# Row maxima of the attention scores: five heads of a block by bf16 copies and three straight from PSUM, in place of four and four

### What does this kernel compute?

```python
def _sparse_attention(z, row, col, bias, Wq, bq, Wk, bk, Wv, bv, Wo, bo):
    q = (z @ Wq + bq).reshape(L, H, D)          # L=1024, H=8, D=64
    k = (z @ Wk + bk).reshape(L, H, D)
    v = (z @ Wv + bv).reshape(L, H, D)
    scale = 1.0 / jnp.sqrt(jnp.asarray(D, z.dtype))
    scores = jnp.einsum('ehd,ehd->eh', q[row], k[col]) * scale + bias
    m = jax.ops.segment_max(scores, row, num_segments=L)
    p = jnp.exp(scores - m[row])
    ssum = jax.ops.segment_sum(p, row, num_segments=L)
    alpha = p / ssum[row]
    out = jax.ops.segment_sum(alpha[:, :, None] * v[col], row, num_segments=L)
    return out.reshape(L, C) @ Wo + bo
```

### Which lines change?

Heads 1, 3, 5, 6 and 7 of a block (HELD) now take the way over the mask matmuls and ScalarE's copies, and heads 0, 2 and 4 (DIRECT) the direct one; head 6 changes sides. The tree runs over five copies in place of four. Its results go to columns of a small buffer and are put into `cmax` by two copies at the end of the stage. The waits for banks, masks and buffers follow the new sides, and the buffer of `iota_n` moves behind the longer copies.

```diff
--- before.py
+++ after.py
@@ -57,6 +57,8 @@
 SEL_AHEAD = 4
 DVE_HEADS = 7
 NROW = 4
+HELD = (1, 3, 5, 6, 7)
+DIRECT = tuple(h for h in range(H) if h not in HELD)
 OT_LAG = 2
 
 
@@ -162,10 +164,10 @@
         kvst = PR[:, :].rearrange("p (s w) -> p s w", s=2)
         kvst_v = kvst[:, :, C:KVW].rearrange("p s (h e) -> p s h e", e=DV)
         mask = PR[:, 0:N].bitcast(bf16).rearrange("p (s w) -> p s w", s=2)
-        held = [rows.bitcast(bf16).rearrange("p (k n) -> p k n", k=H // 2)
-                for rows in (trf[:, N:N + 2048], PV[:, 0:2048])]
+        held = [rows.bitcast(bf16).rearrange("p (k n) -> p k n", k=len(HELD))
+                for rows in (trf[:, N:N + len(HELD) * N // 2], PV[:, 0:len(HELD) * N // 2])]
         masked = [PR[:, N:2 * N], W[:, 2:4, :].rearrange("p s c -> p (s c)")]
-        odd_max = cmax[:, :, :].rearrange("p b (k two) -> p b k two", two=2)[:, :, :, 1]
+        held_max = small[:, 16:24, 0:len(HELD)]
         ohd = [PR[:, 0:2048].bitcast(bf16).rearrange("p (j n) -> p j n", j=GT),
                W[:, 0:4, :].rearrange("p s c -> p (s c)").bitcast(bf16).rearrange("p (j n) -> p j n", j=GT)]
         prod = PR[:, 0:2048].rearrange("p (j c) -> p j c", j=GT)
@@ -173,7 +175,7 @@
         z2 = [PR[:, 0:2048].rearrange("p (b c) -> p b c", c=C), PV[:, 0:2048].rearrange("p (b c) -> p b c", c=C)]
         pv = [PV[:, 0:GT * VW].rearrange("p (j c) -> p j c", j=GT),
               trf[:, N:N + GT * VW].rearrange("p (j c) -> p j c", j=GT)]
-        iota_n = trf[:, N + GT * VW:N + GT * VW + P]
+        iota_n = trf[:, N + len(HELD) * N // 2:N + len(HELD) * N // 2 + P]
         selw = W[:, 0:4, :].rearrange("p s (j n) -> p s j n", j=GT)
         selt = TR[:, 0, :].rearrange("p (s j n) -> p s j n", s=2, j=GT)
         sel = [selt[:, i, :, :] for i in range(2)] + [selw[:, i, :, :] for i in range(4)]
@@ -196,6 +198,16 @@
         code_rows = inv_degree[:, :].bitcast(bf16).rearrange("p (s n) -> p s n", s=NROW)
         sums_ps = ps[:, 4:6, 0:HW]
         shift_ps = ps[:, 7, 0:GT * H]
+
+        def held_until(m):
+
+            return sum(1 for i in range(m + 1) if i % H in HELD)
+
+        def freed_by(m):
+
+            old = m - 4
+            n = held_until(old)
+            return n if old % H in HELD else old + 1 - n
 
         def dve_heads(g, j):
 
@@ -555,7 +567,7 @@
             pool.sem_inc(pool_go, 1)
             for g in range(2, NGATHER):
                 gather(g)
-            pool.wait_ge(even_max, NB * H // 2)
+            pool.wait_ge(even_max, NB * len(DIRECT))
             for g in range(NG):
                 if NGATHER <= g + 3 < NG:
                     gather(g + 3)
@@ -691,7 +703,7 @@
 
             def mask_block(b):
                 if b >= 2:
-                    act.wait_ge(even_max, (H // 2) * (b - 1))
+                    act.wait_ge(even_max, len(DIRECT) * (b - 1))
                 nc.scalar.activation(mask[:, b % 2, :], CT[:, b, :], ACT.Relu, bias=big[:, :],
                                      scale=NEG).then_inc(mask_made, 1)
 
@@ -706,11 +718,11 @@
                     mask_block(b + 1)
                 if b >= 2:
                     act.wait_ge(odd_found, b - 1)
-                for h in range(1, H, 2):
+                for k, h in enumerate(HELD):
                     m = b * H + h
                     act.wait_ge(pair_scores, m + 1)
                     bank = 2 * (m % 4)
-                    nc.scalar.copy(held[b % 2][:, h // 2, :],
+                    nc.scalar.copy(held[b % 2][:, k, :],
                                    ps[:, bank:bank + 2, :].rearrange("p a c -> p (a c)")).then_inc(odd_held, 1)
 
             nc.scalar.activation(warm[:, :], big[:, :], ACT.Exp, scale=0.0)
@@ -1071,23 +1083,23 @@
 
             def even_heads(b):
                 dve.wait_ge(mask_made, b + 1)
-                for h in range(0, H, 2):
-                    m = b * H + h
+                for i, h in enumerate(DIRECT):
+                    m, n = b * H + h, b * len(DIRECT) + i
                     dve.wait_ge(pair_scores, m + 1)
-                    if m >= 4:
-                        dve.wait_ge(even_max, m // 2 - 1)
-                    bank, at = 2 * (m % 4), m // 2 % 2
+                    if n >= 2:
+                        dve.wait_ge(even_max, n - 1)
+                    bank, at = 2 * (m % 4), n % 2
                     vec.tensor_tensor_reduce(out=masked[at],
                                              in0=ps[:, bank:bank + 2, :].rearrange("p a c -> p (a c)"),
                                              in1=mask[:, b % 2, :], scale=1.0, scalar=4 * NEG, op0=ALU.subtract,
                                              op1=ALU.max, accum_out=cmax[:, b, h:h + 1]).then_inc(even_max, 1)
 
             def odd_heads(b):
-                dve.wait_ge(odd_held, (H // 2) * (b + 1))
+                dve.wait_ge(odd_held, len(HELD) * (b + 1))
                 part_max = held[b % 2]
                 for n in (512, 256, 128, 64):
                     link(vec.tensor_tensor(part_max[:, :, 0:n], part_max[:, :, 0:n], part_max[:, :, n:2 * n], ALU.max))
-                vec.tensor_reduce(odd_max[:, b, :], part_max[:, :, 0:64], AX.X, ALU.max).then_inc(odd_found, 1)
+                vec.tensor_reduce(held_max[:, b, :], part_max[:, :, 0:64], AX.X, ALU.max).then_inc(odd_found, 1)
 
             for g in range(SEL_AHEAD):
                 selectors(g)
@@ -1098,9 +1110,11 @@
                 if b == NB // 2:
                     row_selectors(0)
                     row_selectors(1)
-            dve.wait_ge(even_max, NB * H // 2)
+            dve.wait_ge(even_max, NB * len(DIRECT))
             odd_heads(NB - 1)
             dve.wait_ge(odd_found, NB)
+            link(vec.tensor_copy(cmax[:, :, 1:6:2], held_max[:, :, 0:3]))
+            link(vec.tensor_copy(cmax[:, :, 6:8], held_max[:, :, 3:5]))
 
             dve.wait_ge(bmax_out, 1)
             vec.scalar_tensor_tensor(shift[:, :, :], cmax[:, :, :], -1.0,
@@ -1429,22 +1443,22 @@
             for b in range(NB):
                 for h in range(H):
                     m = b * H + h
-                    bank, odd = 2 * (m % 4), h % 2
+                    bank, odd, kept = 2 * (m % 4), h % 2, h in HELD
                     if m >= 4:
-                        pe.wait_ge(odd_held if odd else even_max, m // 2 - 1)
+                        pe.wait_ge(odd_held if (m - 4) % H in HELD else even_max, freed_by(m))
                     if m == 3:
                         pe.wait_ge(codes_made, 1)
-                    if odd:
+                    if kept:
                         pe.wait_ge(mask_made, b + 1)
                     for half in range(2):
                         cols = slice(half * HALF, (half + 1) * HALF)
                         last = mm(ps[:, bank + half, :], QT[odd][:, h // 2, b * P:(b + 1) * P], KTr[:, h // 2, cols],
-                                  start=True, stop=not odd)
-                        if odd:
+                                  start=True, stop=not kept)
+                        if kept:
                             last = mm(ps[:, bank + half, :], ident_n[:, :], mask[:, b % 2, cols], start=False, stop=True)
                     last.then_inc(pair_scores, 1)
-            pe.wait_ge(odd_held, NB * H // 2)
-            pe.wait_ge(even_max, NB * H // 2)
+            pe.wait_ge(odd_held, NB * len(HELD))
+            pe.wait_ge(even_max, NB * len(DIRECT))
             pe.wait_ge(q_split, NB)
```

### What did one profiled run look like?

One profiled execution on the slowest core, in us unless ns is written; L12 is line 12 of the kernel. 1 busy time (PEld: TensorE's weight loads), 2 busy tenths in 40 slices (PEclk: granted clock), 3 DMA queues, 4 the chain that ended last, 5 costly groups with the idle time before them and its releaser, 6 DMA issues.

```text
span 1428.8 us, 19158 instructions
## 1 busy us (share of the span) xinstructions
PE 1246.0 (87%) x4768; PEld 679.2 (48%) x4768; DVE 1002.4 (70%) x1649; ACT 694.9 (49%) x2322; POOL 653.7 (46%) x717
## 2 busy tenths in 40 slices
PE   3599666665587999999999999799999999998997
PEld 2445222221232666776776776444444444443443
DVE  7525799996789999999999999577220154124067
ACT  2204466664464999999999999522100100110010
POOL 5777777777042788888888887000000000000030
PEclk7799799998788999999999999999999999999999
DMA  9813011111032899999999999700101002000001
GB/s 324 252 64 108 7 13 13 10 8 8 7 134 71 302 341 336 348 334 345 343 352 333 358 341 328 259 30 0 59 12 48 0 0 74 0 0 0 0 15 45
DMA packets 116473, 200.93 MB, mean 141 GB/s; under 512 B 53536, under 2 KB 62496, under 8 KB 116128
## 3 DMA queue, kind: packets, MB, share of 16 engines
q0 software_dynamic: 47360, 145.06, 28.6%
q1 hardware_dynamic: 69024, 54.84, 13.5%
HBM read 184.44 MB, written 15.41 MB: 140 GB/s over the span
## 4 chain that ended last, share of the span: by engine, by line
PE 60%; POOL 17%; issue 9%; DVE 8%; DMA 3%; ACT 2%; DVEq 1%; SPq 0%; ACTq 0%; POOLq 0%
POOL records L509 17%; PE ps L1490 13%; PE ps L1560 12%; PE ps L1464 10%; PE ps L1535 4%; PE ps L1575 4%; PE ps L1573 4%; PE ps L1549 4%; DVE score L1028 2%; PE ps L1524 2%; PE ps L1587 2%; PE ps L1585 2%; DMA records<-PV,row_i 2%; PE ps L1441 1%; ACT PV L686 1%
## 5 line engine op out<-in xcount | busy, mean ns | idle before, releaser
L509 POOL DMA_INDIRECT records<-PV,row_i x256 | 265.7, 1038 | 91.4 <-issue 89.6
L569 POOL TENSOR_TENSOR Xw<-Xw,VECw 128x512 f32<-128x512 f32 x8 | 11.4, 1456 | 481.4 <-PE ps L1575 481.4
L1464 PE MATMUL ps<-W,ohT 128*128 x816 | 190.0, 383 | 8.4 <-DVE PR L1023 5.7
L1560 PE MATMUL ps<-CT,Xw 128*128 128x512 f32 x384 | 168.4, 601 | 2.3 <-DVE Xw L901 2.3
L530 POOL DMA_INDIRECT KV<-kv_table,dst_i x136 | 132.7, 976 | 75.4 <-PE ps L1444 38.5
L1028 DVE TENSOR_REDUCE score<-PR 128x32 f32<-128x2048 f32 x68 | 154.7, 2274 | 0.0
L583 ACT ACTIVATE std<-var_e 128x1 f32<-128x1 f32 (+2 forms) x35 | 7.1, 204 | 249.4 <-DVE var_e L879 249.4
L1407 PE MATMUL ps<-PR,oh_b 128*128 128x512 bf16 x272 | 72.2, 412 | 57.9 <-DVE PR L986 30.1
L1464 PEld LDWEIGHTS ps<-W,ohT 128*128 128x128 bf16 x816 | 77.8, 98 | 90.3 <-issue 13.6
L1560 PEld LDWEIGHTS ps<-CT,Xw 128*128 128x128 f32 x384 | 74.0, 193 | 95.8 <-issue 92.5
L644 ACT ACTIVATE TR<-iota_c,recs 128x128 bf16<-128x128 int16 x272 | 87.3, 390 | 43.3 <-DMA recs<-records 34.6
(11 more groups left out here) (273 smaller groups left out, 2337.7 us busy)
## 6 DMA issues: line engine op xcount, KB each, us to landing
inv_degree<-codes SPq DMA_DIRECT2D x68, 128.0 KB, 4.9
W<-weights_t SPq DMA_DIRECT2D x6, 1024.0 KB, 6.5
kv_table<-PR SPq DMA_DIRECT2D x8, 516.0 KB, 2.9
Xw<-in_x SPq DMA_DIRECT2D x2, 2048.0 KB, 10.3
records<-PV,row_i POOLq DMA_INDIRECT x256
weights_t<-ACC SPq DMA_DIRECT2D x3, 1024.0 KB, 7.1
weights_t<-KV SPq DMA_DIRECT2D x3, 1024.0 KB, 7.4
KV<-kv_table,dst_i POOLq DMA_INDIRECT x136, 6.1
```

The costliest lines, as they stand in the source:

```text
L509: nc.gpsimd.indirect_dma_start(out=records[:, :], out_offset=bass.IndirectOffsetOnAxis(ap=row_i[:, t:t + 1], axis=0), in_=rec_src[:, t, :] ...
L1464: last = mm(ps[:, j, :], ohT[:, g % 2, j, :], Qs[:, s, at[half], :], start=s == 0, stop=s == 2)
L1560: last = mm(bank, X[:, b, m % KC * P:(m % KC + 1) * P], CT[:, b, m // KC * HALF:(m // KC + 1) * HALF], start=b == 0, stop=b == NB - 1)
```

### How fast was the old version?

| | |
|---|---|
| Time before, median of 3 | 1426.24 us (1422.45 to 1430.64) |
| Profiled execution, its own time | 1430.77 us |
| Span of its profile | 1428.8 us |
| Busy: TensorE (PE), VectorE (DVE), ScalarE (ACT), GpSimd (POOL) | 1246.0, 1002.4, 694.9, 653.7 us |
| Chain that ended last, by engine | PE 60%, POOL 17%, issue 9%, DVE 8% |
| The stage of the maxima, by its first and last rows | about 392 to 461 us |

### What was predicted before the run?

The prediction took VectorE to set the pace between about 392 and 461 us. Its terms, -3.4 + 0.3 + 1 = -2.1 us out of 1426.24, gave 1424 us, in 1417 to 1431.

### Did it help?

About level: a run takes 0.47% less time than it did.

The changed kernel takes 1420.02 us in the median, against 1426.72 us for the kernel before; the ratio is 0.9953 with a 95% interval of 0.9942 to 0.9963. That is 6.7 us less, and by the interval between 5.3 and 8.3 us.

The account below looks back on a forecast made before the run.

Parts of the forecast that it names:

- the 2.1 us of the sum: Whole kernel: -3.4 us of VectorE work, +0.3 for two small copies, +1 for waits, out of 1426.24 us.
- VectorE sets the pace, and less work for it shortens the stage: Between about 392 and 461 us VectorE is busy 53.87 of 57.70 us; net -0.4 us per block, -3.4 over eight.
- 3.4 - 0.3 = 3.1: Stage: 3.4 us less VectorE work over eight blocks, against about 0.3 us for two new small copies behind the last tree.
- The growth of the tree, +0.72 us: Each block's tree, 3.10 us for four heads, grows with a fifth by at most 0.78 us; 0.72 was taken.
- Sixteen more mask matmuls at 0.42 us, 6.7 us of TensorE: Stage: two more mask matmuls per block, about 6.7 us in all, against about 15 us of idle time on TensorE.
- TensorE's two more mask matmuls a block cost 1 us where its clock is low: Blocks at low clock: VectorE waits for scores, so the extra matmuls cost about 1 us a block there.
- The clock would stay low in parts: Stage: TensorE's clock was 0.88; where low, VectorE waits for scores, as in the 0.87 us ahead of 428.67.
- The next block's third head waits for ScalarE and lets TensorE work under the tree: Next block: its third head waits for ScalarE, not VectorE's fourth maximum, letting TensorE work during the tree; no size given.
- The 1 us counted for waits: Stage: 1 us in all added to the sum for VectorE's waits on extra mask matmuls at low clock.
- The strongest way to the other side: Mask matmuls behind five copies idle VectorE about 1.5 us per block, +12 less 3, about 1435 us; slower: 0.09.

### Why the prediction came out right, and which of its steps did not

The prediction was 1424 us in 1417 to 1431, most likely no difference above 0.5%. Measured were 1420.02 us and a ratio of 0.9953 (0.9942 to 0.9963). The time is inside the range, 3 us above its lower end; the ratio is just inside the half per cent, and its interval reaches across. The gain of 6.7 us was three times the 2.1 us of the sum, so that the forecast held owes something to the width of the range.

Three terms are used below. "The stage" is the time from VectorE's first direct maximum to the instruction that makes the shift. VectorE's "waits" are what lies between the starts of a direct maximum and of what follows it, beyond the 1.14 to 1.15 us of an undisturbed one. Each of the two kernels was traced twice; where two figures stand side by side, they are the first and the second trace. The "first blocks" are the two whose direct maxima VectorE takes ahead of its first tree.

**VectorE sets the pace, and less work for it shortens the stage: held.** This is the main cause. A block without waits fell from 7.67 to 7.10 us on VectorE, since 1.14 us of direct maximum went and the tree over bf16 copies grew only from 3.10 to 3.67 us. Over eight blocks that is 4.6 us, less 0.5 us for the two small copies at the end: 4.1 us, where the prediction had 3.4 - 0.3 = 3.1. All four traces agree on it: the stage less its waits is 68.16 - 5.95 = 62.2 and 64.64 - 2.24 = 62.4 us before, 62.18 - 4.16 = 58.0 and 63.62 - 5.55 = 58.1 us after. The timed runs agree as well. With the mask matmuls left out of both kernels, three direct heads in place of four took the ratio from 0.9971 (0.996 to 0.9982) to 0.9945 (0.9931 to 0.9959), 3.7 us. With them, and the four direct heads put at 0, 1, 2 and 4, it went from 0.9983 (0.9966 to 1.0) to the changed kernel's 0.9953, 4.3 us.

**The growth of the tree, +0.72 us: mis-sized.** It is 0.57 us. In the kernel before, the four elementwise steps took 1.22, 0.70, 0.43 and 0.29 us as their length was halved, so 1024 elements cost about 0.52 us and each step has some 0.18 us that doesn't grow. Five heads in place of four add 960 elements over the four steps, 0.49 us, and the reduction 0.07: those figures gave 0.56. The Trainium skill, in VectorE: DVE Perf Modes, under the errata on the extra latency of each instruction, gives a fixed part of 151 cycles at 0.96 GHz for an fp32 elementwise operation of two tensors, an estimated 0.157 us. The trace is near it: with two bf16 elements a cycle, an estimate by that page for the first step is (1280 + 151) / 0.96 = 1491 ns, and 1486 ns were measured. With 0.15 us less in each of eight blocks this step makes 1.2 us of the miss.

**Sixteen more mask matmuls at 0.42 us, 6.7 us of TensorE: misread.** 0.42 us is the length of one record, and the records overlap. At full clock the matmuls start 0.22 us apart, so sixteen are about 3.5 us; at half clock they start 0.43 us apart.

**TensorE's two more mask matmuls a block cost 1 us where its clock is low: not borne out after the first tree.** There VectorE never waited for scores in either trace of the changed kernel; but the clock was at its upper level in both as long as scores were computed, so the case that the step prices did not arise. With all 80 mask matmuls taken out of the changed kernel the ratio was 0.9945 in place of 0.9953, inside the noise, and the stage 1.75 us shorter. What counts is not how many matmuls a block has but which stand between the bank that VectorE frees and the next direct head. During the tree TensorE fills the four banks with heads 0 to 3 of the next block, and stops until VectorE has read head 0. Before, VectorE then had only heads 2 and 4 to do, 2.3 us, while TensorE had to issue eight matmuls, those of heads 4, 5 with its mask, and 6. In steps of 0.22 us that fits; in steps of 0.43 it does not, and in the first trace head 6 was waited for by 0.6 to 1.2 us, three times. The clock was 0.84, 0.81 and 0.83 in the stretches with these waits (403 to 412, 421 to 430 and 438 to 446 us) and 0.97 and 1.00 in the two between. With head 6 moved to the copies, the last direct head is head 4, two matmuls behind the freed bank, and heads 5, 6 and 7 are scored under the tree.

That the order matters is shown by three direct heads put at 0, 4 and 6, with the same work on every engine: 1.0027 (1.0009 to 1.0046) against 0.9953, 10.6 us slower, with 9.5 us of waits after the first tree. That the early order helps when four heads stay direct is likely, not shown: with heads 0, 1, 2 and 4 direct no wait was left after the first tree, and the kernel took 0.9983 of before, 2.4 us less, but the interval of 0.9966 to 1.0 includes no difference. And the low clock was never tried on the changed kernel's later blocks: its 26 matmuls a block at 0.43 us would be 11.2 us, an estimate, against 7.10 us on VectorE, so a clock that stayed low through whole blocks would let TensorE set the pace.

**The clock would stay low in parts: after the first tree it did not, in either trace.** From 403 to 446 us the granted clock and the matmuls on record were as follows (columns: length, busy us of PE, PEld, DVE, ACT and POOL with their instructions, clock, DMA share, GB/s):

```profile
403.00:446.00 43.00, 32.11 (x125) 12.81 (x123) 39.35 (x70) 25.88 (x26) 11.61 (x15) 0.89 0.24 87
```

```profile
403.00:446.00 43.00, 34.98 (x158) 14.84 (x158) 42.11 (x69) 34.65 (x37) 13.17 (x15) 1.00 0.28 95
```

The first line is before, the second after. TensorE ran at its upper level, 2.4 GHz, all through the stretch of the changed kernel, and partly at 1.2 GHz before. Its longest wait for VectorE was 2.3 us before and 1.8 us after:

```profile
PE ps L1441 <- DVE cmax L1080: 12.2, 6, 2.3
```

```profile
PE ps L1455 <- DVE cmax L1092: 7.9, 6, 1.8
```

(The view of the waits: total us, times, longest.) The Trainium skill, in TensorE: Matmul & The Clock Gate, under the second failure mode, describes a kernel that cycles through PSUM banks and whose clock moves between the two levels as TensorE idles between groups. The trace of before fits that; in the changed kernel, which cycles through the banks too, the clock stayed up over this stretch. Why it stayed up is open. The shorter waits are a candidate, but they don't order the traces: with the direct heads at 0, 1, 2 and 4 the longest wait was 1.6 us and the clock 0.96, and in the second trace of the kernel before it was 2.6 us and the clock 0.96 too. No run set the clock apart.

**The next block's third head waits for ScalarE and lets TensorE work under the tree: wrong in its reason.** In both kernels TensorE stops under the tree at the same place, the bank of head 0, as the two waits above show, six times each. It does work longer under the tree and waits less, 7.9 in place of 12.2 us, but because heads 5 and 6 are now scored there and there are more mask matmuls to issue. ScalarE did have room for the fifth copy, 38.05 us busy of 51.70.

**What the prediction left out: the first blocks.** Before the first tree there is none to work under, and TensorE, behind the mask matmuls of heads 5, 6 and 7, is late for the next block. In the changed kernel:

```profile
399.95 0.81 PE L1455 MATMUL ps<-KV 128*128 128x512 bf16 x3
...
400.68 1.23 DVE L1092 CUSTOM_DVE_ANT_0 W<-ps,PR 128x1024 f32<-128x1024 f32 x1 [1.89 <-issue]
```

(The profile names no releaser for this wait of 1.9 us; that it is for the first two of the matmuls at 399.95, the scores of the second block's head 0, is read from the order of the program and the times.) VectorE's waits in the first blocks were 3.0 and 1.5 us before and 4.2 and 5.6 us after, a mean of 2.6 us more. Part of that is the clock and not the change. In the first 5.7 us of the stage it was 0.72 and 1.00 before and 0.74 and 0.50 after; the pair with about the same clock, 3.0 and 4.2 us, differs by 1.2 us. Without the mask matmuls the changed kernel waited 2.3 us there.

**The 1 us counted for waits: about right, by luck.** In the mean of the two traces of each kernel the waits of the whole stage went from 4.1 to 4.9 us, 0.8 us more. But they did not come where the prediction had them: after the first tree they went from 2.9 and 0.7 us to none, and in the first blocks they grew.

**What stays open.** Work accounts for 4.1 us. By the traces the stage gained 3.5 us in the mean, (68.16 + 64.64) / 2 - (62.18 + 63.62) / 2, and the timed runs say 5.3 to 8.3. The 2.4 us that four early direct heads gained would fill the gap, but that figure is not clear of zero, and two traces of each kernel, with the clock different in each, don't fix the share of the waits. The time outside the stage varied by 7.6 us among the traces of all variants, where their work is nearly the same. One part of it is a single wait of VectorE for TensorE at about 920 us, 6.1 and 3.8 us before and 3.9 and 7.2 us after, which follows no variant. So the missing 2 to 3 us could not be placed.

The strongest way to the other side that was named, masks that come late behind five copies and leave VectorE idle by 1.5 us a block, did not come.

### What carries over to other kernels?

When a consumer sets the pace, price an alternative path by the work that it puts on that same engine: 1.14 us of reading PSUM went for 0.57 us more of a batched tree, where the some 0.18 us a step that don't grow are paid once for all heads. When buffers rotate between two consumers, look at which item is the last of the slower one before its long stretch, and count what the producer must issue between the freed buffer and that item; put the costly items where the long stretch hides them. Here the same split in another order was 10.6 us slower, in a kernel whose changed split had gained 6.7. Trace each kernel more than once before sizing its waits: the kernel before had 6.0 us of them in one trace and 2.2 in the other.

### What did the runs show of the hardware?

- Over the same 43 us, from 403 to 446 us, the eight traces had 82, 91, 125, 126, 128, 134, 158 and 159 matmuls on record at a granted clock of 0.84, 0.85, 0.89, 0.96, 0.92, 0.96, 1.00 and 1.00, and TensorE's longest wait for VectorE was 3.7, 3.0, 2.3, 1.6, 2.5, 2.6, 1.8 and 1.8 us. So more matmuls went with a higher clock, roughly; the longest wait does not order it. Which is the cause is not shown, and in four of the traces (82, 91, 126 and 128) some 40 of the whole kernel's matmul records are missing.
- Matmuls of 512 columns start 0.22 us apart at the upper clock level and 0.43 us apart at the lower one, while their records last 0.38 and 0.63 us.
- A wait that there is at one clock level and not at the other varies from one execution to the next: the unaltered kernel had 2.9 us of waits after its first tree at a clock of 0.89 and 0.7 us at 0.96.
